# Gated cross attention and two local-attention layers on eight cores: products of plain q, k, v weights in place of fused ones, and single softmax operations in the layers

### What is the reference?

```python
# 64 batches, 64 tokens, 128 wide; everything fp32
# cross attention: 16 heads of 64; keys and values from the 64 context rows and the 64 latents
ln = layer_norm(layernorm(x), g_latent, b_latent)
xn = layer_norm(ctx, g_media, b_media)
q = (ln @ Wq) * 64 ** -0.5                        # 16 heads of 64
k, v = split(concatenate([xn, ln], axis=1) @ Wkv) # 128 rows for each batch
sim = where(mask, -big, einsum(q, k))             # the mask covers context rows only
x = x + tanh(g_xattn) * (softmax(sim) @ v @ Wout + bout)
# two layers on layernorm(x), added to x times tanh(g_ffn); 8 heads of 64, window 64
h = shift_token(y)               # the upper 64 channels come from the token before
q, k, v = split(h @ wqkv)        # 3 x 512
q, k = rotary(l2norm(q) * qs, l2norm(k) * ks)
y = y + (softmax(8 * q @ k.T, causal) @ v) @ wo
h = layer_norm(shift_token(y))
a, g = split(h @ w1 + b1)        # 2 x 341
y = y + (a * gelu(g)) @ w2 + b2
```

### What does the change do?

Cross attention is written anew. Wq and Wkv are loaded as they are (six pieces of 512 columns), split into high and low parts, and multiplied with the transposed normalised rows: keys and queries come out transposed, two heads to a chunk of 128 partitions, values by rows. The scores are 64 deep and are made on quarters of the array (two parities of heads by two batches), the mixing takes the values directly in fp32, with no low parts, and Wout follows in fp32, pair by pair. In the layers the scores of both parities lie in neighbouring banks; one operation takes their maxima, one subtracts these, one takes the exponentials, one the sums and one normalises. q and k are multiplied by their inverse norms ahead of the transposition, both on GpSimd, and a power on GpSimd takes the place of logarithm, exponential and a Newton step. The token shift is made while PSUM is emptied, not by a matmul. Several tiles of the layers become double (FT, PTf, OTf, nTh, nTl, u). Banks are given out by a table, stage by stage, and the list of turns is new. The cut diff:

```diff
-    "scores": [337, 354, 403, ...],          # 16 units, turns up to 3018
-    "cross_out": [711, 753, ..., 1342, 1353],
-    "shifted": [1266, 1288, 1478, 1515, 2087, 2156, 2261, 2283],
+    "scores": [10, 21, 22, 28, 46, 50, 52, 53],   # 8 operations, turns up to 180
+    "cross_out": [62, 63, 64, 65, 80, 81, 91, 94],
+    "y_transposed": [74, 75, 89, 100, 127, 128, 141, 142],
+BANK = {"keys": [0, 2, 1, 0, 6, 4, ...], "scores": [2, 2, 4, 2, 4, 6, 4, 2], ...}
...
+            tokens(0)
+            sp.dma_start(p1[:, :], pack1).then_inc(s_p1, 16)
+            for i in range(4):
+                cross_weights(i)
+            tokens(1)
...
-            def qk_products(k): ...
-            def vo_products(g): ...
-            def mixed(n): ...
-                for k, (l, r) in enumerate(((KXh, PTh), (KXh, PTl), (KXl, PTh))):
+            def keys(i):
...
+                r, b = slice(c * P, (c + 1) * P), slice(4 * s, 4 * s + 4)
+                triple(bank[bk][:, :], (XWh[:, 0, r], XWl[:, 0, r]), (kvh[:, b, :], kvl[:, b, :])).then_inc(s_K, 1)
+            def values(i):
...
+                triple(bank[bk][:, :], (kvh[:, b, :], kvl[:, b, :]), (XWh[:, 2, r], XWl[:, 2, r])).then_inc(s_V, 1)
+            def scores(m):
...
+                for b in range(2):
+                    for e in range(2):
...
+                        nc.tensor.matmul(cols, ones[r, 0:64], ctx_mask, start=True, stop=False, skip_group_check=True)
...
+                for c in range(4):
+                    for b in range(2):
+                        for e in range(2):
+                            r, q = slice(64 * e, 64 * e + 64), slice(64 * b, 64 * b + 64)
+                            at = (t % 2) * P + 64 * b
+                            last = nc.tensor.matmul(bank[bk + e][q, c * KEYS:(c + 1) * KEYS],
+                                                    QT[s][r, 4 * hh + c, at:at + 64],
+                                                    KT[s][r, 4 * hh + c, 2 * (t % 2) + b, :],
+                                                    start=False, stop=(c == 3), skip_group_check=True)
+            def values_mixed(m):
...
+                            last = nc.tensor.matmul(bank[bk][64 * e:64 * e + 64, c * P + 64 * b:c * P + 64 * b + 64],
+                                                    VT[t // 2][:, 2 * (t % 2) + b, h * DH:(h + 1) * DH],
+                                                    PTs[:, (2 * m + e) % PT_RING, c, q], start=True, stop=True)
+            def cross_out(m):
...
+                for c in range(4 * hh, 4 * hh + 4):
+                    last = nc.tensor.matmul(bank[bk][:, 0:DIM], OT[:, t % 2, c, :], Wout[:, c, :],
+                                            start=(c == 0), stop=(c == CHUNKS - 1))
...
-                nc.tensor.matmul(bank[2][0:64, 0:P], y[:, 0:64], ident, start=True, stop=True)
-                nc.tensor.matmul(bank[2][64:P, 0:P], y[:, 64:P], shift, start=True, stop=True).then_inc(A["h"], 1)
+                nc.tensor.transpose(bank[bk][:, 0:P], Y[:, j % pairs, :], ident).then_inc(A["t"], 1)
...
+            def q_scaled(j):
+                scaled(0, j, "aq", "nq")
+            def k_scaled(j):
+                scaled(1, j, "ak", "nk")
...
+            def scores_shifted(j):
...
+                m = fm[:, j, :].rearrange("p (c e) -> p c e", e=2)[:, :, :, None].to_broadcast([P, 4, 2, SEQ])
+                dve.tensor_tensor(Pf[:, j % 2, :, :, :], sv, m, ALU.add).then_inc(A["sh"], 1)
...
-            def exps_f(i):
...
-                for c in range(4):
-                    last = act.activation(Pf[:, j % 2, c, e, :], bank[5 + e][:, c * SEQ:(c + 1) * SEQ], ACT.Exp,
-                                          bias=fb[:, j % 2, c, e:e + 1],
-                                          scale=rn[:, j % 2, 2 * c + e:2 * c + e + 1])
+            def exps_f(j):
...
+                act.activation(Pf[:, j % 2, :, :, :], Pf[:, j % 2, :, :, :], ACT.Exp).then_inc(A["e"], 1)
```

More of the change, by code:

```diff
@@ L32 @@
 F_SCALE = 8.0
-NEWTON_SCALE = 2.0 ** (2.0 / 3.0)
-NEWTON_CONST = 1.5 * 2.0 ** (1.0 / 3.0)
-SUPER = PAIRS // 2
 UNITS = 4 * PAIRS
 TILES = LAYERS * PAIRS
+PR_RING, PT_RING = 4, 4
+WARM_UP = 13
+TABLE_BACK = (1, )
 TURN = {
[L46 to L78, removed]
-    "shifted": [1266, 1288, 1478, 1515, 2087, 2156, 2261, 2283],
[L80 to L130, removed]
-}
@@ L132 @@
[L132 to L149, removed]
+    "constants": [0, 16],
+    "mask_rows": [0],
@@ new lines @@
+    "x_stats": [0, 8],
+    "x_rstd": [1, 6],
+    "x_centred": [1, 9],
+    "cross_weights_high": [1, 2, 3, 6, 7, 9],
+    "key_weights_low": [4, 5],
+    "cross_weights_low": [2, 3, 4, 5],
+    "x_normalised": [2, 3, 10, 11],
+    "kv_transposed": [0, 1, 11, 12],
+    "kv_high": [4, 5, 18, 26],
+    "kv_low": [6, 7, 16, 26],
+    "keys": [3, 4, 5, 6, 15, 16, 17, 18, 26, 27, 29, 30, 31, 32, 33, 34],
+    "keys_out": [10, 11, 12, 13, 21, 22, 23, 24, 30, 31, 33, 34, 35, 36, 37, 38],
+    "queries": [2, 7, 8, 9, 40, 41, 42, 47],
@@ new lines @@
+    "mlp_residual": [134, 145, 178, 180],
+}
+BANK = {
+    "kv_transposed": [0, 1, 0, 1],
+    "keys": [0, 2, 1, 0, 6, 4, 5, 2, 7, 6, 7, 6, 1, 4, 7, 1],
+    "queries": [1, 2, 1, 0, 5, 7, 6, 7],
+    "values": [4, 5, 4, 6, 0, 2, 1, 1, 6, 7, 0, 2, 3, 6, 0, 6],
+    "scores": [2, 2, 4, 2, 4, 6, 4, 2],
+    "probs_transposed": [6, 1, 1, 7, 4, 6, 2, 7, 0, 1, 6, 1, 2, 3, 6, 2],
+    "values_mixed": [4, 1, 1, 7, 4, 6, 3, 2],
+    "cross_out": [0, 6, 6, 3],
+    "y_transposed": [0, 1, 0, 4, 0, 3, 7, 3],
+    "q_product": [2, 4, 0, 4, 0, 3, 7, 3],
+    "k_product": [2, 1, 2, 2, 3, 2, 4, 5],
+    "value_product": [1, 6, 1, 3, 0, 1, 7, 2],
+    "qk_transposed": [6, 4, 0, 6, 4, 0, 4, 2],
+    "local_scores": [6, 2, 0, 0, 0, 0, 0, 4],
+    "probs_transposed_f": [6, 3, 3, 0, 2, 0, 2, 4],
+    "values_mixed_f": [6, 3, 3, 0, 2, 0, 2, 4],
+    "out_product": [6, 3, 3, 1, 2, 0, 2, 4],
+    "mlp_shifted": [6, 1, 0, 4],
+    "mlp_transposed": [6, 1, 0, 4],
+    "gate_blocks": [6, 1, 0, 4],
+    "linear_blocks": [3, 6, 2, 5],
+    "third_blocks": [0, 7, 5, 2],
+    "mlp_down": [0, 7, 5, 2],
+}
@@ new lines, with __init__, wait_ge, due @@
+class Waits:
+    def __init__(self, engine):
+        self.engine, self.passed = engine, {}
+    def wait_ge(self, semaphore, value):
+        if value > self.passed.get(id(semaphore), 0):
+            self.passed[id(semaphore)] = value
+            self.engine.wait_ge(semaphore, value)
+def due(turn, stage):
+    return [i for i, at in enumerate(TURN[stage]) if at == turn]
+def turns(*stages):
+    return 1 + max([at for stage in stages for at in TURN[stage]], default=-1)
+XW_PIECES = 6
+LAYER_PIECES = [p for l in range(LAYERS) for p in ([("qkv", l, c) for c in range(3)] + [("w1", l, 0)])]
@@ new lines, in build @@
+        VX1 = sb("VX1", [P, pairs])
+        RX1 = sb("RX1", [P, pairs])
+        mx = sb("mx", [P, UNITS, 4])
+        sm = sb("sm", [P, UNITS, 4])
+        rc = sb("rc", [P, UNITS, 4])
+        ss = sb("ss", [P, TILES, 16])
+        rn = sb("rn", [P, TILES, 16])
+        fm = sb("fm", [P, TILES, 8])
+        fs = sb("fs", [P, TILES, 8])
+        fr = sb("fr", [P, TILES, 8])
+        ST2 = sb("ST2", [P, 2 * PER_LAYER, GROUP, 6])
+        MV = sb("MV", [P, 2 * PER_LAYER, GROUP, 2])
+        ve = sb("ve", [P, 2 * PER_LAYER, GROUP])
@@ new lines, in build @@
+        split = [split_weights(0)]
+        Pr = sb("Pr", [P, PR_RING, 4, KEYS])
+        PTs = sb("PTs", [P, PT_RING, 4, P])
+        OT = sb("OT", [P, 2, CHUNKS, P])
+        V1x = sb("V1x", [P, 4, XW])
+        with ExitStack() as second:
+            QT1 = second.enter_context(nc.sbuf_tensor("QT1", [P, CHUNKS, 4 * SEQ], fp32))
+            KT1 = second.enter_context(nc.sbuf_tensor("KT1", [P, CHUNKS, 4, KEYS], fp32))
+        split.append(split_weights(1))
+        padding = sb("padding", [P, CHUNKS * 12 * SEQ - 2 * (3 * INNER + 2 * HID)])
@@ new lines, in build, with early @@
+        Wh, Wl, W1h, W1l = zip(*split)
+        with ExitStack() as first:
+            def early(name, shape, dt=fp32):
+                return first.enter_context(nc.sbuf_tensor(name, shape, dt))
+            XC = early("XC", [P, NB, DIM])
+            XN = early("XN", [P, NB, DIM])
+            kvh = early("kvh", [P, NB, KEYS], fp32r)
+            kvl = early("kvl", [P, NB, KEYS], fp32r)
+            XWh = early("XWh", [P, 3, XW], fp32r)
+            XWl = early("XWl", [P, 3, XW], fp32r)
+            QT0 = early("QT0", [P, CHUNKS, 4 * SEQ])
+            KT0 = early("KT0", [P, CHUNKS, 4, KEYS])
+            V0x = early("V0x", [P, 4, XW])
@@ L348, in build @@
-        SC, MA, BI, E, SU, RE, PN = ([sem(f"f_{what}{e}") for e in range(2)]
-                                     for what in ("scores", "negative_max", "exp_bias", "exp", "sum", "rec", "probs"))
+        s_st, s_ag, s_v1, s_r1 = sem("x_stats"), sem("x_aggr"), sem("x_var_eps"), sem("x_rstd")
+        s_xc, s_xn = sem("x_centred"), sem("x_normalised")
```

(140 more changed lines are left out.)

1469 lines of the change are left out of this document (583 added, 886 removed), and 4 rows, old and new, of tables (A, M).

### What did one profiled run look like?

How to read it: one execution, slowest core, us unless ns; L and a number is a source line. 1 busy time by engine, 2 the same in 40 slices (tenths; PEclk the granted TensorE clock), 3 DMA queues, 4 the chain that set the end, 5 groups by cost and what they waited for, 6 DMA issues and landing times.

```text
span 189.1 us, 4253 instructions; the slowest of 8 cores (183.1 to 189.1 us)
## 1 busy us (share of the span) xinstructions
PE 163.4 (86%) x1483; PEld 137.0 (72%) x1483; DVE 124.9 (66%) x326; ACT 130.4 (69%) x361; POOL 99.5 (53%) x157
## 2 busy tenths in 40 slices
PE   7189999999999999997898998866969978988583
PEld 2066999899999999794585886856747758768472
DVE  0189846976796878899788446284697992373731
ACT  5123788998999987435779784845666997846732
POOL 1070694077557374258778855052278896340810
PEclk9859999999999999999879999998899999999879
DMA  4895000991000100000101100000010011000000
GB/s 105 213 277 177 5 0 2 264 292 39 0 3 14 61 3 2 0 2 16 42 0 31 29 3 0 3 0 0 0 40 19 2 28 31 5 0 3 0 28 28
DMA packets 10970, 8.37 MB, mean 44 GB/s; under 512 B 4763, under 2 KB 9670, under 8 KB 10950
## 3 DMA queue, kind: packets, MB, share of 16 engines
q1 hardware_dynamic: 10804, 7.91, 15.2%
q10 hardware_dynamic: 146, 0.20, 0.4%
HBM read 6.79 MB, written 0.26 MB: 37 GB/s over the span
## 4 chain that ended last, share of the span: by engine, by line
PE 61%; DVE 12%; ACT 9%; issue 7%; POOL 6%; DMA 4%; SPq 1%; ACTq 0%; POOLq 0%; DVEq 0%
PE bank L498 7%; PE bank L516 6%; PE bank L478 5%; PE bank L529 5%; PE bank L687 4%; PE bank L646 4%; DMA WkT<-in_wkT 4%; PE bank L489 4%; PE bank L657 3%; PE bank L717 3%; PE bank L621 3%; PE bank L431 3%; PE bank L578 3%; DVE ssc L1134 3%; ACT Pf L897 2%
## 5 line engine op out<-in xcount | busy, mean ns | idle before, releaser
L1321 POOL TENSOR_TENSOR Pr<-Pr,rc 128x512 f32<-128x512 f32 x16 | 17.1, 1068 | 20.8 <-DVE rc L1032 20.8
L1354 POOL TENSOR_TENSOR qr<-rab 128x512 f32<-128x512 f32 x16 | 20.2, 1280 | 12.5 <-DVE rab L1113 12.5
L826 ACT ACTIVATE Pr<-bank,mx 128x128 f32<-128x128 f32 x64 | 23.0, 398 | 0.6 <-DVE mx L1027 0.6
L1113 DVE TENSOR_TENSOR rab<-bank,RT 128x1024 f32<-128x1024 f32 x16 | 19.4, 1218 | 2.8 <-PE bank L578 1.7
L897 ACT ACTIVATE Pf<-bank,fb,rn 128x64 f32<-128x64 f32 x64 | 20.2, 417 | 1.0 <-POOL fb L1335 0.7
L498 PE MATMUL bank<-KT,QP 128*128 128x128 f32 x128 | 17.0, 276 | 0.0
L498 PEld LDWEIGHTS bank<-KT,QP 128*128 128x128 f32 x128 | 15.9, 191 | 0.4
L826 ACT ACTIVATION_READ_ACCUMULATOR Pr<-bank,mx 128x1 f32 x64 | 15.3, 239 | 0.0
L1038 DVE TENSOR_TENSOR PTl<-bank,PTh 128x512 fp32r<-128x512 f32 x16 | 11.0, 687 | 4.1 <-ACT PTh L818 3.0
L1341 POOL TENSOR_TENSOR Pf<-Pf,fr 128x256 f32<-128x256 f32 x16 | 9.7, 612 | 6.9 <-DVE fr L1149 6.9
L1142 DVE TENSOR_REDUCE fm<-bank 128x4 f32<-128x256 f32 x16 | 6.7, 421 | 9.6 <-PE bank L621 9.6
(11 more groups left out here) (163 smaller groups left out, 544.3 us busy)
## 6 DMA issues: line engine op xcount, KB each, us to landing
Wraw<-in_wqkv SPq DMA_DIRECT2D x2, 768.0 KB, 7.9
VX<-V SPq DMA_DIRECT2D x16, 64.0 KB, 2.1
W1raw<-in_w SPq DMA_DIRECT2D x2, 341.0 KB, 5.2
pack<-in_pack SPq DMA_DIRECT2D x1, 552.0 KB, 9.0
WqT<-in_wqT SPq DMA_DIRECT2D x2, 256.0 KB, 7.6
WkT<-in_wkT SPq DMA_DIRECT2D x2, 256.0 KB, 7.8
WvT<-in_wvT SPq DMA_DIRECT2D x1, 512.0 KB, 6.9
Wout<-in_wout SPq DMA_DIRECT2D x1, 512.0 KB, 8.0
```

The source lines that it names most:

```text
L826: last = act.activation(Pr[:, u4, i, :], sv[:, i, :], ACT.Exp, bias=mx[:, u4, i:i + 1], accum_out=sm[:, u4, i:i + 1])
L1113: return dve.tensor_tensor(rab[:, j % 2, w, :, :, :], src[:, None, :, :].to_broadcast([P, 2, FH, DH]), RT[:, j // pairs, w, :, None, :].to ...
L1321: pool.tensor_tensor(Pr[:, n % 4, :, :], Pr[:, n % 4, :, :], rc[:, n % 4, :, None].to_broadcast([P, 4, KEYS]), ALU.mult).then_inc(s_pn, 1)
L1354: last = pool.tensor_tensor(qr[:, j % 2, w, :, :].rearrange("p h (s d) -> p h s d", s=2), cos, sin, ALU.add)
```

### What were the times without the change?

| | |
|---|---|
| time, median of 3 | 196.98 us (193.01 to 197.5) |
| span of the profiled execution, slowest of 8 cores | 189.1 us |
| spans of the 8 cores | 183.1 to 189.1 us |
| PE busy | 163.4 us (86%) |
| PE weight loads busy | 137.0 us (72%) |
| DVE busy | 124.9 us (66%) |
| ACT busy | 130.4 us (69%) |
| POOL busy | 99.5 us (53%) |
| instructions | 4253 |

### What did the forecast say?

It took cross attention (20 to 80 us) as bound by TensorE's products and the layers after it by waits on short chains; +12 - 2 - 5 - 8 = -3 us against 194 us gave 191 us, range 182 to 202.

### Faster or slower?

Run time went up by 2.4%.

| | before | after |
|---|---|---|
| time, median | 195.0 us (191.34 to 197.5, 4 runs) | 196.76 us (196.06 to 197.51, 4 runs) |
| ratio to before | | 1.0237, 95% interval 1.0181 to 1.0294 |
| span of the profiled execution | 189.1 us | 195.1 us |
| PE busy | 163.4 us | 156.7 us |
| DVE busy | 124.9 us | 128.5 us |

The kernel became slower by 2.4%, about 4.6 us; the interval reaches from 1.8 to 2.9%. The ratio is that of undisturbed executions; the two medians hold some disturbed ones of the kernel before, and so lie nearer together. TensorE is busy 6.7 us less and ScalarE 33.5 us less; GpSimd is busy 16.8 us more.

What follows compares the result with a forecast made beforehand.

Steps and rivals of the forecast that it cites:

- the sum +12 - 2 - 5 - 8 = -3 us: Whole kernel: TensorE products +12 us, shift products gone -2, earlier keys -5, layers' idle time back -8.
- a base of 194 us: Whole kernel before the change: 194 us, taken as the middle for its median of 197 us.
- the last term: In the layers, from 80 us on: 8 of TensorE's 20 idle us come back.
- TensorE's sum: Matrix products: 56 us removed, 67 us added, so TensorE's work grows by about 12 us.
- The scores on quarters of the array: Cross attention: 256 instructions of 128 columns, taken as 20 us; 28 us at the whole array's price.
- The mixing: Cross attention: the new mixing products were taken as 10 us of added TensorE work.
- 56 removed: Cross attention: old scores, queries, masks, mixing, output and weight products that go, 56 us of TensorE work.
- The slow side: Quarter products don't overlap, scores take 28 us, mixing 14, layers give nothing back: about 203 us; slower by over 2%: 0.30.
- The earlier start: Front of cross attention: keys need only tokens and one split weight, so work starts about 5 us earlier.

### Why was the prediction wrong?

The forecast was 191 us, faster by over 2% as the most likely class, from the sum +12 - 2 - 5 - 8 = -3 us on a base of 194 us. The kernel became 2.4% slower, 4.6 us, so it moved the other way, though the time of 196.8 us lies inside the range of 182 to 202.

**The main cause is one GpSimd operation that the sum left out.** The change makes the inverse norms of q and k by a power on GpSimd, 16 elements on each partition, 2.91 us each and 23.3 us for the eight tiles, in place of a logarithm and an exponential on ScalarE (0.2 us each) and a Newton step of about 1.2 us. Put back alone, the old way brought the changed kernel from a ratio of 1.0237 to 1.0004 (0.9958 to 1.005), level with the kernel before. That is 4.5 us, not all of it surely the power's: six of the eight cores of the changed kernel had 14 to 17 us at a clock of 0.81, which with the old way none had, and on the two cores free of it in both the gain was 1.7 and 3.5 us. The power alone, in the kernel before, made it 7.0% slower (205.7 us). With a single multiplication in its place the changed kernel took 184.5 us, 4.2% under the kernel before.

**The step that failed is the last term, 8 us of the layers' idle time got back.** It counted what ScalarE sheds (that held: 130.4 to 96.9 us) and named eight more GpSimd multiplications, but neither priced the power nor asked which engine the layers' chain runs through. It runs through GpSimd: rotary sum, norms, scaling, then TensorE's transposition. From 80 to 110 us GpSimd works 28.65 of 30 us, and its share of the chain that ended last goes from 6 to 28%; ScalarE, whose relief was credited, held 9% of it before. TensorE's wait for the scaled q and k grows from 1.5 us to 9.6 us. In the kernel before it was:

```profile
PE bank L603 <- POOL qr L1375: 1.5, 3, 1.0
```

TensorE's idle time from 80 us on, of which 8 us were to come back, grew instead: 19.8 us in the kernel before, 26.4 us in the changed one, 24.0 us in the changed one with the old norms (stretch and TensorE's busy time, in this order):

```profile
80.00:189.10 109.10, 89.33 (x954) 73.18 (x953) 69.97 (x169) 71.73 (x160) 60.66 (x105) 0.95 0.06 14
80.00:195.10 115.10, 88.67 (x1016) 73.86 (x1015) 72.88 (x155) 49.55 (x88) 77.22 (x62) 0.88 0.06 13
80.00:190.80 110.80, 86.78 (x1014) 73.21 (x1012) 74.02 (x155) 52.00 (x104) 60.83 (x86) 0.91 0.08 13
```

So the term fails even without the power: no wait had been named from which the 8 us would come. The price could have been read before: the same kind of power on one element took 555 ns and on two 694 ns in the kernel before, so an estimate from these two is 0.55 + 15 x 0.14 = 2.6 us for sixteen.

```profile
L1276 POOL TENSOR_TENSOR R<-V,mhb 128x2 f32<-128x2 f32 x4 | 2.8, 694 | 14.7 <-DVE V L967 14.6
L1305 POOL TENSOR_TENSOR RX<-VX,mhb 128x1 f32<-128x1 f32 x4 | 2.2, 555 | 1.3 <-DVE VX L1069 1.2
```

**TensorE's sum, forecast to grow by 12 us, shrank.** The scores on quarters of the array were taken as 20 us. They take about 7.5 us in eight blocks, five like the first line here and three of 1.05 us where the clock was 0.81; the second line is a block of the mixing, the third one of the layers' scores.

```profile
51.77 0.87 PE bank L502 x32
...
56.05 1.08 PE bank L528 x32
...
116.04 0.68 PE bank L606 x32
```

32 instructions of 128 columns in 0.87 us are 27 ns each, where a whole array's takes 111 ns: four quarters at work together. The layers' score products, by which the term was scaled, took the two batches in turn within one parity of heads and so used two quarters, 0.61 us for 16 instructions of 64 columns, 38 ns each; these go round all four. The layers' scores go round all four in the changed kernel as well, and take 0.68 us for 32 (last line), 21 ns each. The page "TensorEngine Tiling (Array Packing)" of the Trainium skill, under Key Properties, has it that different tiles can load weights and multiply in parallel; the trace agrees. The mixing, two halves of the columns, takes 8.7 us for the 10 taken. With 22 us for keys and values, 5.8 for queries, 7.1 for the output and 2.5 for the masks, 54 us stand against 56 removed: -2 us, not +12. Without this second error the forecast would have been about 17 us below the kernel before, and farther off: the two errors partly cancelled, and that the time lies inside the range is luck. The slow side was added up wrongly too: 8 us more for the scores, 4 for the mixing and nothing back from the layers turn -3 into +17, some 211 us on the base of 194, not 203. And the base was high: 196.8 us at a ratio of 1.0237 puts the kernel before at 192.2 us.

**The earlier start, forecast at 5 us, came to 2.9 us (15.05 for 17.92 us).** The first query product stands ahead of the keys in TensorE's order and waits 5.3 us. What it waits for is in the main the transfer of Wq, which lands at 12.9 us, and then the split into high and low part (0.64 and 1.27 us). The clock after that idle start is 0.50 until past 20 us on the slowest core. The kernel before had such a stretch too, earlier, after 4.7 us of waiting for its first weights:

```profile
10.00:18.00 8.00, 7.68 (x40) 5.48 (x41) 7.04 (x27) 2.79 (x7) 3.35 (x5) 0.71 0.82 252
```

With warm-up products in the gap the clock from 15 to 24 us was 1.00 instead of 0.87 on one core, but the spans of the cores not held at 0.81 (189.1 to 191.2 us) were no shorter than those of the changed kernel's two such cores (189.9 and 190.8 us). So no gain from a warmer start is shown.

**A smaller cost probably lay in GpSimd's order at the end.** The mlp's inverse deviation stood behind the bias work, 2.4 us in each of the last two groups, and in the last of them both stood in the chain that ended last. With the two turned round alone, the ratio went from 1.0237 to 1.0105 (1.0044 to 1.0167). The median span of the profiled executions did not move (191.3 us both), and the stretches at 0.81 were gone with it, so the size stays open. This order was not looked for in the diff.

What remains open is why the changed kernel with the old norms only equals the kernel before (1.0004), though TensorE has 8.7 us less to do in it (154.7 for 163.4 us). The time is seen as idle time of TensorE, 36.1 us for 25.7: 2.7 us more in the first 15 us (busy 6.6 us for 9.3), 3.5 us more from 15 to 80 us, and 4.2 us more after that. One new wait in it is for the low part of the shifted rows from VectorE (4.1 us), the tile that is now made while PSUM is emptied. The mean clock is lower as well, 0.92 for 0.95; the shares were not separated. The added scaling of q is not part of it: left out, it changed nothing that can be seen (1.0023, interval 0.9914 to 1.0131).

### What carries over to other kernels?

Before crediting what a change takes from one engine, price every operation that it gives to another, and find the engine through which the latency chain of the stage runs: an engine busy for 53% of the span can be the limit of the one stage that matters. A small tile is no small cost when the operation is a slow one; look for the same operation in the profile at two sizes and extrapolate. When products are cut into quarters of the array, look which quarters follow one another in the loop before scaling from another loop's price. And before a low clock is put down to an idle stretch, look at the other cores of the same execution: here 0.50 followed the idle stretch on all of them, 0.81 came on some and on others not.
